# Two graph layers on one core: loads of the first stage in another order, x in three parts

## What was changed

x is loaded in three parts (tiles 28 to 31, 0 to 11, 12 to 27) instead of two. The first part goes first on SyncE's queue; before, it was on ScalarE's queue, and the other 28 tiles stood behind strip 1. Far part and panel 2 are issued after strip 5 and no longer after strip 7; far part and panel 3 after strip 10 and no longer after strip 11; strip 11 and the third part of x come behind them. Statistics and scales of x move with its parts.

```diff
@@ -41,6 +41,8 @@
              (7, 7): 12}
 
 FAR_SLOT = {1: 4, 2: 3, 3: 8}
+
+X_LOTS = [(28, 32), (0, 12), (12, 28)]
 
 LAST_UNITS = [(1, 5), (4, 5), (0, 6), (2, 6), (6, 6), (3, 7), (5, 7), (7, 7)]
 E = 3
@@ -155,7 +157,7 @@
         def scalar_banks(t):
             return [0, 1]
 
-        s_x = [sem(f"x_landed{i}") for i in range(2)]
+        s_x = [sem(f"x_landed{i}") for i in range(len(X_LOTS))]
         s_w = sem("weights_landed")
         s_nat = [sem(f"natural_landed{i}") for i in range(2)]
         s_far = [sem(f"far_landed{i}") for i in range(3)]
@@ -327,28 +329,36 @@
                     if p == place:
                         load_unit(u, NM * CH)
 
+            def load_x(lot):
+                a, b_ = X_LOTS[lot]
+                sp.dma_start(xs[:, a * P:b_ * P].rearrange("p (t f) -> p t f", f=F),
+                             x_in[a * P:b_ * P, :].rearrange("(t p) f -> p t f", p=P)).then_inc(s_x[lot], 16)
+
+            def load_strips(a, b_):
+                for k in range(a, b_):
+                    load_strip(k)
+
+            load_x(0)
             for k in range(G):
                 load_natural(k)
                 load_strip(k)
-                if k == 1:
-                    sp.dma_start(xs[:, 0:NM * CH].rearrange("p (t f) -> p t f", f=F),
-                                 x_in[0:NM * CH, :].rearrange("(t p) f -> p t f", p=P)).then_inc(s_x[1], 16)
+
 
             load_far(1)
+            load_x(1)
             load_panel(1)
-            for k in range(G, 2 * G):
-                load_strip(k)
+            load_strips(G, G + 2)
             sp.wait_ge(s_natsum, 2 * G)
             load_far(2)
             load_panel(2)
-            for k in range(2 * G, 3 * G):
-                load_strip(k)
+            load_strips(G + 2, 3 * G - 1)
             sp.wait_ge(s_natsum, 3 * G)
             sp.wait_ge(s_step, 2 * G)
             load_far(3)
             load_panel(3)
-            for k in range(3 * G, 4 * G):
-                load_strip(k)
+            load_strip(3 * G - 1)
+            load_x(2)
+            load_strips(3 * G, 4 * G)
 
             sp.wait_ge(s_natsum, 4 * G)
             for q in range(4, NC):
@@ -420,15 +430,14 @@
 
         @block.scalar
         def _(act):
-            act.dma_start(xs[:, NM * CH:N].rearrange("p (t f) -> p t f", f=F),
-                          x_in[NM * CH:N, :].rearrange("(t p) f -> p t f", p=P)).then_inc(s_x[0], 16)
             act.dma_start(w_ts[:, :], w_t).then_inc(s_w, 16)
             act.dma_start(w1_raw[:, :], w1).then_inc(s_w, 16)
             act.dma_start(bs[:, :], b).then_inc(s_w, 16)
             act.wait_ge(s_const, 7)
 
             def std_x(lot):
-                n = G if lot == 0 else NM * G
+                a, b_ = X_LOTS[lot]
+                n = b_ - a
                 act.wait_ge(s_var, lot + 1)
                 nc.scalar.activation(tmp[:, 0, 0:n], tmp[:, 4, 0:n], ACT.Sqrt, bias=zero[:, 0:1]).then_inc(s_std, 1)
 
@@ -447,8 +456,6 @@
                                      bias=zero[:, 0:1]).then_inc(s_root, 1)
                 act.wait_ge(s_coef, k + 1)
                 features(k, 0)
-                if k == 1:
-                    std_x(1)
             act.wait_ge(s_w, 48)
             for dst in (w1_hi, w1_both):
                 nc.scalar.activation(dst[:, 0:K], w1_raw[:, :], ACT.Copy).then_inc(s_w1, 1)
@@ -458,12 +465,16 @@
                     for t in range(G):
                         nc.scalar.activation(far_of(q, t), far_of(q, t), ACT.Copy,
                                              accum_out=natsum[:, q, t:t + 1]).then_inc(s_natsum, 1)
+                if q == 1:
+                    std_x(1)
                 act.wait_ge(s_rows, q)
                 nc.scalar.activation(root[:, q * G:(q + 1) * G], rows[:, q * G:(q + 1) * G], ACT.Sqrt,
                                      bias=zero[:, 0:1]).then_inc(s_root, 1)
                 act.wait_ge(s_coef, G + q)
                 for t in range(G):
                     features(q * G + t, q % 2)
+                if q == 3:
+                    std_x(2)
 
             def leave_psum(c):
                 act.wait_ge(s_done, c + 1)
@@ -629,14 +640,16 @@
                 return nc.vector.scalar_tensor_tensor(out=dst[:, 0:n, 1], in0=tmp[:, 1, 0:n], scalar=-0.5, in1=rstd,
                                                       op0=ALU.mult, op1=ALU.mult)
 
-            def stats_x(lot, a, b_):
+            def stats_x(lot):
+                a, b_ = X_LOTS[lot]
                 dve.wait_ge(s_x[lot], 16)
                 for t in range(a, b_):
                     v.inc(nc.vector.bn_stats(stats[:, t, :], tile(xs, t)))
                 v.wait(dve)
                 variance(stats[:, a:b_, :], b_ - a, v).then_inc(s_var, 1)
 
-            def scales_x(lot, a, b_):
+            def scales_x(lot):
+                a, b_ = X_LOTS[lot]
                 dve.wait_ge(s_std, lot + 1)
                 then(ln_scales(b_ - a, ln[:, a:b_, :], v), v)
 
@@ -693,24 +706,26 @@
                 nc.vector.tensor_tensor(coef[:, q % 2, :, 1], ln[:, a:a + G, 1], deg[:, a:a + G],
                                         ALU.mult).then_inc(s_coef, 1)
 
-            stats_x(0, NM * G, T)
-            scales_x(0, NM * G, T)
+            stats_x(0)
+            scales_x(0)
             for k in range(G):
                 first_degree(k)
                 add_strip(k)
-                if k == 1:
-                    stats_x(1, 0, NM * G)
-                    scales_x(1, 0, NM * G)
             dve.wait_ge(s_w1, 2)
             for dst in (w1_lo[:, 0:K], w1_both[:, K:2 * K]):
                 nc.vector.tensor_tensor(dst, w1_raw[:, :], w1_hi[:, 0:K].bitcast(F32),
                                         ALU.subtract).then_inc(s_w1_lo, 1)
+            stats_x(1)
+            scales_x(1)
             for q in range(1, NC):
                 column_sum(q)
                 degrees(q)
                 if q < NM:
                     for k in range(q * G, (q + 1) * G):
                         add_strip(k)
+                if q == 3:
+                    stats_x(2)
+                    scales_x(2)
 
             def leave_psum(c):
                 dve.wait_ge(s_done, c + 1)
```

## The computation

```
h = relu(layernorm(x));  d = adj.sum(axis=1) ** -0.5
x = x + ((adj * d[:, None] * d[None, :]) @ h) @ W.T          # x 4096x128, adj 4096x4096, W 128x128
h = relu(layernorm(x));  node = h @ W1                       # W1 128x16
x = x + relu(adj @ einsum('nk,nkf->nf', node, einsum('nc,kcf->nkf', h, W2)) + node @ b)
```

## The kernel as it stood

| | |
|---|---|
| time, median of 3 runs | 636.12 us (635.41 to 637.1) |
| the profiled execution | 634.44 us, span 632.6 us |
| TensorE matmul busy | 548.0 us (87%) |
| VectorE busy | 415.6 us (66%) |
| ScalarE busy | 276.0 us (44%) |
| HBM read | 143.74 MB, mean 231 GB/s over the span |
| chain that ended last | PE 63%; DMA 10%; POOL 10%; issue 5%; SPq 5%; DVE 4% |

### One profiled run, no edit

How to read it: one execution, slowest core, us unless ns; L and a number is a source line. 1 busy time by engine, 2 the same in 40 slices (tenths; PEclk the granted TensorE clock), 3 DMA queues, 4 the chain that set the end, 5 groups by cost and what they waited for, 6 DMA issues and landing times.

```text
span 632.6 us, 6564 instructions
## 1 busy us (share of the span) xinstructions
PE 548.0 (87%) x1952; PEld 351.8 (56%) x1952; DVE 415.6 (66%) x738; ACT 276.0 (44%) x488; POOL 94.2 (15%) x115
## 2 busy tenths in 40 slices
PE   0096394697999999999998988997999999999997
PEld 0032241343444444445687767774777877877875
DVE  0277755868775431123399999987787887887785
ACT  0328202111011010112387875876666666666663
POOL 0000000000000000000156666699000000000000
PEclk9997697698999999999998997999999999999999
DMA  8999769698965968520000000002899999999941
GB/s 358 297 417 405 318 221 398 247 386 312 397 236 194 376 242 310 200 66 2 0 1 1 2 1 0 0 2 84 297 355 374 365 353 380 358 357 378 357 160 34
DMA packets 59866, 146.16 MB, mean 231 GB/s; under 512 B 2480, under 2 KB 7232, under 8 KB 57280
## 3 DMA queue, kind: packets, MB, share of 16 engines
q1 hardware_dynamic: 54240, 142.35, 60.6%
q10 hardware_dynamic: 5600, 3.49, 1.9%
HBM read 143.74 MB, written 2.10 MB: 231 GB/s over the span
## 4 chain that ended last, share of the span: by engine, by line
PE 63%; DMA 10%; POOL 10%; issue 5%; SPq 5%; DVE 4%; ACT 1%; POOLq 0%; DVEq 0%; ACTq 0%
PE ps L883 21%; PE ps L995 18%; PE ps L999 9%; DMA slots<-adj_t 7%; POOL accs L388 5%; PE ps L904 4%; SPq L318 4%; PE ps L894 4%; DMA xs<-x 3%; POOL accs L390 3%; PE ps L858 1%; DVE accs L777 1%; PE ps L875 1%; PE ps L987 1%; PE ps L877 1%
## 5 line engine op out<-in xcount | busy, mean ns | idle before, releaser
L839 DVE TENSOR_TENSOR adj_lo<-units,adj_hi 128x2048 fp32r<-128x2048 f32 x64 | 148.5, 2323 | 41.2 <-ACT adj_hi L585 41.2
L883 PE MATMUL ps<-strips,feat 128*128 128x512 f32 x248 | 120.9, 635 | 38.9 <-ACT feat L437 38.9
L585 ACT ACTIVATE adj_hi<-units 128x2048 fp32r<-128x2048 f32 x64 | 122.6, 1920 | 60.0 <-PE ps L999 60.0
L883 PEld LDWEIGHTS ps<-strips,feat 128*128 128x128 f32 x248 | 50.4, 206 | 102.4 <-issue 93.9
L995 PE MATMUL ps<-adj_hi,mixed_hi 128*128 128x512 f32 x256 | 101.5, 396 | 3.5 <-ACT adj_hi L585 3.5
L995 PE MATMUL ps<-adj_hi,mixed_lo 128*128 128x512 f32 x256 | 99.9, 390 | 0.0
L388 POOL TENSOR_TENSOR accs<-accs,prods 128x512 f32<-128x512 f32 x32 | 43.3, 1352 | 342.5 <-DVE accs L777 336.7
L511 ACT ACTIVATE prods<-ps,node 128x128 f32<-128x128 f32 x256 | 69.3, 377 | 8.4 <-PE ps L877 7.5
L999 PE MATMUL ps<-adj_lo,mixed_hi 128*128 128x512 f32 x256 | 70.8, 398 | 1.7 <-DVE adj_lo L839 1.7
L659 DVE TENSOR_TENSOR part<-part,strips 128x3072 f32<-128x3072 f32 (+6 forms) x27 | 60.3, 2232 | 11.5 <-DMA strips<-adj_t 10.0
L883 PE MATMUL ps<-slots,feat 128*128 128x512 f32 x144 | 66.5, 594 | 0.0
(11 more groups left out here) (104 smaller groups left out, 538.9 us busy)
## 6 DMA issues: line engine op xcount, KB each, us to landing
units<-adj_t SPq DMA_DIRECT2D x64, 1024.0 KB, 6.4
slots<-adj_t SPq DMA_DIRECT2D x22, 1024.0 KB, 12.3
slots<-adj SPq DMA_DIRECT2D x5, 2048.0 KB, 11.8
strips<-adj_t SPq DMA_DIRECT2D x4, 1792.0 KB, 11.7
strips<-adj_t SPq DMA_DIRECT2D x4, 1536.0 KB, 11.5
strips<-adj_t SPq DMA_DIRECT2D x8, 768.0 KB, 9.8
strips<-adj_t SPq DMA_DIRECT2D x4, 1280.0 KB, 15.1
strips<-adj_t SPq DMA_DIRECT2D x4, 1024.0 KB, 13.3
```

The lines of the kernel that those rows point to most:

```text
L585: nc.scalar.activation(adj_hi[u % 2][:, :], unit[u], ACT.Copy).then_inc(s_hi, 1)
L839: nc.vector.tensor_tensor(adj_lo[u % 2][:, :], unit[u], adj_hi[u % 2][:, :].bitcast(F32), ALU.subtract).then_inc(s_lo, 1)
L883: ins = nc.tensor.matmul(total[c][:, :], feat[:, k, :], chunk_of(k, c), start=k == 0, stop=False)
```

## Forecast, written ahead of the run

Until about 148 us loads were taken as the bound, then TensorE without a gap. Third row sums 25 us earlier, less about 2 us for the next group, gave 23 to 24 us off 636.1: 612.5 us, range 606 to 621.

## Measured

New time over old: 1.0052, so slower.

The changed kernel takes 639.98 us (median of 6 runs, 638.73 to 640.37) against 636.46 us before (6 runs): ratio 1.0052, 95% interval 1.0038 to 1.0066. It became 3.5 us slower; 24 us less were forecast. The profiled execution took 639.75 us, its span is 637.9 us. The profiled execution of the kernel before (634.44 us) was shorter than each of its six timed runs (635.41 to 637.1 us), so the two spans, 632.6 and 637.9 us, lie 5.3 us apart and the medians 3.5.

A forecast was written before the change was run, and what follows sets the result against it.

The forecast's parts named there:

- The step that failed: Second row sums: panel 2, issued after strip 5, no longer waits for strip 7's place; they come near 90 us instead of 116.
- the third row sums 25 us earlier: Third row sums: far part and panel 3, issued at about 103 us, land near 118 instead of 143.5, 25 us earlier.
- TensorE starts near 14 us: Start of the kernel: with the first x tiles ahead of everything, TensorE starts near 14 instead of 31.66 us.
- Panel 2 lands at 86 us: Second panel: 33.6 MB stand in front of its landing, at about 400 GB/s 86 us, instead of landing at 112.0.
- Strip 7 keeps TensorE until about 103: Before panel 3: strips 6 and 7 land behind panel 2 and keep TensorE until about 103 us, when panel 3 is issued.
- Panel 3 lands near 118: Third panel: 5.2 MB of far part and panel take 14 us, landing near 118 instead of 143.5 us.
- The term for the fourth row sums: Group after panel 3: TensorE needs 24 us, 10.5 MB more loads 26 us and the column sum, costing about 2 us.
- The way to the other side: Strips 6, 7, 11 and panel 4 each keep TensorE waiting 14.5 us; some 29 us eat the 25: 640 us; slower 0.03.

## Afterwards

### Why the prediction was wrong

**The main cause.** TensorE can form the row sums of a place (a group of four tiles) only when VectorE has the column sum ready: strips that are already there plus a panel, four units of 1 MiB. VectorE works in program order, and its program was not reordered with the loads. It adds the strips of a place first and the units of the next panel afterwards. The change issues panels 2 and 3 ahead of strips 6, 7 and 11, so VectorE now stands waiting for the last strip while the panel lands and lies in memory, and then adds four units in one block of about 10.3 us. The third column sum was ready 4.0 us after the last landing before (143.5 to 147.5 us) and 13.0 us after it now (134.3 to 147.4): the last landing came 9.2 us earlier, and 9.0 us of that went into the block. The block at place 2 costs loads as well: it brings row sums 2 at 107.0 us, these hold TensorE in the middle of strip 7, and the queue issues panel 3 only when strip 7 is multiplied. So the DMA engines moved nothing from 103.7 us, when strip 10 had landed, to 114.7. With VectorE's additions put into the order of the loads and nothing else touched, panel 3 was issued 9.9 us earlier, row sums 3 came at 128.2 us instead of 147.4, and the kernel took 620.78 us instead of 639.98.

**The step that failed** is "row sums 2 come near 90 instead of 116" and, with the same addition, the third row sums 25 us earlier: they came at 107.0 us, 9 earlier, and at 147.4 instead of 147.5, not earlier at all. The prediction took a column sum as a tail of some 4 us behind the panel's landing. That was true only of an order in which the panel lands last. It checked the queue of the loads and the multiplications against the new order, but not the engine that adds. This accounts for 19.2 of the 27.5 us between the forecast and the measured time (639.98 against 620.78 with the additions reordered).

**A smaller part of the same step** remains with the additions in the order of the loads: row sums 2 came at 99.4 us there, not near 90. The second column sum contains all strips up to strip 7, and its row sums stand in the middle of strip 7's multiplications; the new order puts strip 7 behind panel 2, and it landed at 93.5 us. Likewise row sums 3 came at 128.2 us and not near 122, with strip 11 landing at 124.4 behind panel 3. The prediction dated the row sums by the panel alone.

**What was right.** TensorE starts near 14 us: it was 15.3. Panel 2 lands at 86 us: it was 86.0. Strip 7 keeps TensorE until about 103, when panel 3 is issued: 104.8 with VectorE in the order of the loads, but 114.7 in the changed kernel. Panel 3 lands near 118: 121.2 and 131.1. So the sum of the loads was sound, and 16 of the forecast 24 us are there once VectorE follows (620.78 against 636.43).

**The x half**, three parts of x with the panels in their old order, did what was said of it: alone it took 630.78 us against 636.43, with row sums 1 at 67.3 instead of 73.7. **The panel half**, the panels ahead of the strips with x as before, took 643.90 us alone: its block of additions costs more than the earlier panel gives.

**The term for the fourth row sums** was also set by the wrong engine. The prediction set 24 us of TensorE for a group against 26 us of loads and so gave 2 us to loads. In the changed kernel row sums 4 wait for VectorE, which between row sums 3 and 4 has strips to add (9.5 us), the third part's statistics (5.9 us) and a block of 10.3 us; they come at 176.8 us, 2.5 later than before. The 24 us were misread too: they belong to the groups behind row sums 4. From row sums 3 to 4 the kernel before took 26.8 us, its chain showing

```profile
148.60 25.84 PE ps L883 x56
```

for the group. TensorE's own work is thus about as long as the loads, and the 2 us rest on the misreading. With the third part's statistics left out the time fell to 637.79 us, but the fourth row sums still came at 177.1, so the statistics' share is not settled.

**The way to the other side** named 640 us, and 639.98 was measured, but its mechanism is not the one that was found. It had the idle time change its owner, and this is so: TensorE's waits in the first 250 us are 67.6 us before and 68.5 after. But it had TensorE run dry for want of strips, and in the changed kernel TensorE waited 3.5 us for strips in all and 44.5 us for column sums. That the number agrees to 0.02 us is luck.

**The stages behind.** From the last row sums to the end of the span the profiled kernel before took 383.5 us and the changed one 386.3, with the same work: more than half of the 5.3 us between the two spans. These windows (us, then the busy time of PE, PEld, DVE, ACT and POOL, PEclk, DMA share, GB/s) show that stretch before and after:

```profile
249.10:632.60 383.50, 366.41 (x1523) 268.84 (x1521) 276.54 (x527) 231.98 (x413) 93.11 (x104) 0.99 0.48 171
251.60:637.90 386.30, 368.70 (x1523) 271.21 (x1521) 276.46 (x527) 231.62 (x413) 93.07 (x104) 0.98 0.48 170
```

The same 1523 matmuls take 2.3 us longer where the mean granted clock is 0.98 instead of 0.99. With the third part's statistics left out the stretch took 383.9 us, with 366.5 us of matmuls at 0.99; the other three variants took 385.8 to 386.3 us, with 368.6 to 368.8 us of matmuls at 0.98. So the length of the stretch goes with the clock.

**What stays open** is why the clock falls for longer in some kernels' executions than in others; no run isolates it. It bears on 2 to 3 us, as much as the whole difference that leaving out the statistics made, and not on the 19.2 us of the main cause, which stand at row sums 3 already.

### What to carry to other kernels

When loads are reordered, walk through the program of every engine that consumes them, not only the queue and the engine on the critical path: an engine in program order turns an early load behind a late one into a block of work after the late one. The sign to look for is a long wait for one load followed by consumers of other loads with no wait at all. And a tail "from landing to result" read from a trace holds only for the order of arrival in which it was read.

### What the runs showed of the hardware

**A small load beside large ones.** The first x part (256 KB) took 21.5 us from issue to landing on ScalarE's queue, with two natural tiles of `adj` and two strips, 7.5 MiB, on SyncE's queue beside it, and 3.2 us at the head of SyncE's queue. The Trainium skill (DMA: Bandwidth & Descriptors, "Issuing engines are not separate DMA queues") says that loads from different engines run on the same DMA engines and interleave. The trace agrees: the second queue gave no way past the first.

**The clock after an idle spell.** In the changed kernel TensorE did nothing for 10.96 us in front of row sums 3. The eight row sums then took 1.87 us, against 0.95 without such a wait, and the window from 140 to 150 us shows a granted clock of 0.50, the lower level of 1.2 GHz. So late row sums cost 0.9 us more in themselves. A shorter spell sometimes does it too. The start of the last stage before (TensorE):

```profile
443.84 0.50 PE L995 MATMUL ps<-adj_hi,mixed_hi 128*128 128x512 f32 x1 [2.48 <-ACT adj_hi L585]
444.18 0.39 PE L995 MATMUL ps<-adj_hi,mixed_lo 128*128 128x512 f32 x1
```

and after:

```profile
446.86 0.79 PE L1010 MATMUL ps<-adj_hi,mixed_hi 128*128 128x512 f32 x1 [2.48 <-ACT adj_hi L596]
447.45 0.63 PE L1010 MATMUL ps<-adj_hi,mixed_lo 128*128 128x512 f32 x1
```

The idle time ahead is 2.48 us in both, but in one the matmuls behind it run at the full 2.4 GHz (granted clock 1.00 from 447 to 453 us) and in the other at half of it (0.50 from 446 to 452.6). By 462 us the changed kernel is 5.2 us behind the one before, where it was 3.0 behind at the start of the stage (ScalarE's adj_hi at 444.9 us against 441.9), so the spell at half the clock cost about 2.2 us. The Trainium skill (TensorE: Matmul & The Clock Gate, "What's actually happening") says that the clock has two levels and that the same kernel can differ in where it changes. The traces here agree on the two levels; they are of two kernels, so whether the difference is of that kind is not shown.
